# First stage of a four-stage graph and mixture-of-experts layer in a new order on all engines, with four unread products per group

## What was changed

The first stage's lists of all five engines are put in another order, and its PSUM banks are assigned anew; the waits that guard the banks follow. The rotary products, the sums `qr`/`kr` and `v` of a group now come in the same iteration as its projections instead of the next one; the expert weights' split (`wh_`, `wl_`) comes one and two iterations earlier. The unread products become four per iteration instead of six, with other waits, and stop after iteration NG. The depth is four iterations instead of five. The four small weight loads move from the SP queue to the ACT queue, and `wq_raw` comes first on the SP queue. The weights' preparation on DVE stands behind the first group's `xn` instead of ahead of it. 18 unread products follow the first stage on TensorE, and 11, 10 and 2 stand in the first group of the third stage. The changed bank waits inside the product functions are left out here.

```diff
-            B_DEG, B_GNNT, B_GNN, B_HT, B_V = 6, 0, 2, 2, 1
-            B_PQ, B_PQS, B_PK, B_PKS = 7, 3, 0, 1
-            B_PRT, B_Y = (2, 3), (4, 5)
-            B_YT, B_WO, B_F2T, B_LOGITS, B_RANK = 6, 5, 1, 1, 7
-            DEEP = 5
+            B_DEG, B_GNNT, B_GNN, B_HT, B_V = 7, 2, 0, 2, 3
+            B_PQ, B_PQS, B_PK, B_PKS = 2, 7, 4, 5
+            B_PRT, B_Y = (6, 7), (0, 1)
+            B_YT, B_WO, B_F2T, B_LOGITS, B_RANK = 7, 1, 0, 3, 2
+            DEEP = 4
...
-            router = Steps(sem("router"), "carb lg top topi topf oh sel rk ohr ssum slotf dtop slot keep car")
+            router = Steps(sem("router"), "lg top topi topf oh carb sel rk ohr slotf slot keep ssum dtop car")
...
-                    for dst, src in ((gw[:, :], gnn0_w), (gb[:, :], gnn0_b.partition_broadcast(P)),
-                                     (ln[:, 0:1], ln1), (ln[:, 1:2], ln2), (wo_sb[:, :], wo), (rw[:, :], router0),
-                                     (wq_raw[:, :], wqkv)):
+                    for dst, src in ((wq_raw[:, :], wqkv), (rw[:, :], router0), (wo_sb[:, :], wo)):
...
                     def body(g, p):
                         rstd0(g[0])
-                        qr(g[1])
-                        kr(g[1])
+                        sc(1, g[3], p[3])
+                        sc(2, g[3], p[3])
+                        sc(3, g[3], p[3])
                         rms(g[2])
-                        sc(3, g[3], p[3])
                         sc(4, g[3], p[3])
+                        rstd1(g[0])
                         sc(5, g[3], p[3])
                         sc(6, g[3], p[3])
                         sc(7, g[3], p[3])
-                        rstd1(g[0])
                         sc(0, g[2], p[2])
-                        sc(1, g[2], p[2])
-                        sc(2, g[2], p[2])
+                        qr(g[0])
+                        kr(g[0])
                     sweep2(pool, body)
...
+                    for dst, src in ((gw[:, :], gnn0_w), (gb[:, :], gnn0_b.partition_broadcast(P)), (ln[:, 0:1], ln1), (ln[:, 1:2], ln2)):
+                        act.dma_start(dst, src).then_inc(ld_w, 16)
                     S.preload_act_table(ACT.Exp)
...
                         tT_(g[0])
-                        etop_(g[3])
+                        vd(g[1])
+                        exp(g[1])
+                        hp_(g[0])
+                        prTc(g[1])
+                        hi(g[0])
                         flat_(g[2], p[2])
-                        exp(g[1])
-                        vd(g[1])
-                        prTc(g[1])
-                        hp_(g[0])
-                        hi(g[0])
+                        etop_(g[2])
+                        f_(g[0])
+                        wh_(g[0])
                         yTc(g[1])
-                        f_(g[0])
                         ssq(g[1])
                         f2Tc(g[1])
-                        wh_(g[1])
                     sweep2(act, body)
...
                         st0(g[0])
                         mv0(g[0])
                         var0(g[0])
+                        f2_(g[2])
+                        xn_(g[0])
                         if first(g[0]):
                             weights()
-                        qc(g[1])
-                        qs(g[1])
-                        ks(g[1])
-                        kc(g[1])
-                        f2_(g[2])
-                        car(g[3])
-                        xn_(g[0])
+                        mask(g[1])
                         ssv_(g[2])
-                        carb(g[2])
-                        mask(g[1])
                         max_(g[1])
+                        z_(g[3])
                         nmax(g[1])
-                        lg_(g[2])
+                        den_(g[3])
                         x1_(g[0])
-                        top_(g[2])
-                        topi_(g[2])
-                        topf_(g[2])
                         st1(g[0])
                         mv1(g[0])
+                        var1(g[0])
+                        car(g[3])
+                        lg_(g[2])
+                        degc(g[0])
+                        top_(g[2])
+                        rec_(g[3])
+                        topi_(g[2])
+                        nmr_(g[0])
+                        topf_(g[2])
                         oh_(g[2])
-                        var1(g[0])
+                        carb(g[2])
                         sel_(g[2])
-                        degc(g[0])
-                        nmr_(g[0])
+                        base(g[2])
+                        wl_(g[2])
                         rk(g[2])
                         ohr_(g[2])
+                        slotf_(g[2])
+                        slot(g[2], p[2])
                         ssum(g[2])
-                        z_(g[3])
-                        slotf_(g[2])
-                        base(g[2])
+                        lo(g[0])
                         dtop_(g[2])
-                        slot(g[2], p[2])
-                        den_(g[3])
-                        rec_(g[3])
+                        gate(g[3])
                         rden_(g[1])
                         yn_(g[1])
-                        gate(g[3])
-                        lo(g[0])
-                        wl_(g[4])
+                        qs(g[0])
+                        qc(g[0])
+                        ks(g[0])
+                        kc(g[0])
                     sweep2(dve, body)
...
+                    def warm3(g):
+                        if exists(g + 3):
+                            pe.wait_ge(at["degc"], g + 4)
+                        elif exists(g + 2):
+                            pe.wait_ge(at["mask"], g + 3)
+                        elif exists(g + 1):
+                            pe.wait_ge(at["yTc"], g + 2)
+                        T.matmul(banks[7][:, 0:2 * P], ident, cst[:, 0:2 * P], start=True, stop=True)
+
                     def warm0(g):
+                        if exists(g + 1):
+                            pe.wait_ge(router.sem, router.at("lg", g + 1))
+                        elif exists(g + 2):
+                            pe.wait_ge(at["vd"], g + 3)
+                        T.matmul(banks[3][:, 0:2 * P], ident, cst[:, 0:2 * P], start=True, stop=True)
+
+                    def warm2(g):
+                        if exists(g - 1):
+                            pe.wait_ge(at["mask"], g)
+                        T.matmul(banks[5][:, 0:2 * P], ident, cst[:, 0:2 * P], start=True, stop=True)
+
+                    def warm1(g):
                         if exists(g):
-                            pe.wait_ge(at["tT"], g + 1)
-                        elif exists(g - 1):
-                            pe.wait_ge(at["kc"], g)
-                        T.matmul(banks[0][:, 0:2 * P], ident, cst[:, 0:2 * P], start=True, stop=True)
-
-                    def warm1(g):
-                        T.matmul(banks[0][:, 0:2 * P], ident, cst[:, 0:2 * P], start=True, stop=True)
-
-                    def warm2(g):
-                        T.matmul(banks[0][:, 0:2 * P], ident, cst[:, 0:2 * P], start=True, stop=True)
-
-                    def warm3(g):
-                        T.matmul(banks[0][:, 0:2 * P], ident, cst[:, 0:2 * P], start=True, stop=True)
-
-                    def warm4(g):
-                        if exists(g - 1):
-                            pe.wait_ge(at["rden"], g)
-                            pe.wait_ge(at["yn"], g)
-                        T.matmul(banks[4][:, 0:2 * P], ident, cst[:, 0:2 * P], start=True, stop=True)
-
-                    def warm5(g):
-                        T.matmul(banks[4][:, 0:2 * P], ident, cst[:, 0:2 * P], start=True, stop=True)
+                            pe.wait_ge(at["f2"], g + 1)
+                        T.matmul(banks[1][:, 0:2 * P], ident, cst[:, 0:2 * P], start=True, stop=True)
+                    def filling(i):
+                        return not isinstance(i, int) or i < NG + 1
+
                     def body(g, i):
                         gnnT(g[0])
+                        gnn(g[0])
+                        deg_(g[0])
                         logits(g[2])
-                        gnn(g[0])
-                        v(g[1])
-                        deg_(g[0])
+                        if filling(i):
+                            warm3(i - 3)
+                        if filling(i):
+                            warm0(i - 3)
+                        if filling(i):
+                            warm2(i - 0)
                         prT_(g[1])
                         rank(g[2])
-                        warm0(i - 0)
-                        warm1(i - 0)
+                        if filling(i):
+                            warm1(i - 2)
+                        hT(g[0])
                         y(g[1])
-                        hT(g[0])
-                        yT_(g[1])
-                        warm2(i - 0)
-                        warm3(i - 0)
```

(76 more changed lines are left out.)

## The computation

```python
x = x + _L0_gnn_ref(_layernorm(x), adj, L0_gnn_weight, L0_gnn_bias)   # adj @ (x @ w) + b
x = x + _L0_ffn_ref(_layernorm(x), ...)   # causal attention over 64 nodes, 4 heads; then router, top 2 of 8 experts
x = x + _L1_gnn_ref(_layernorm(x), adj, L1_gnn_weight, L1_gnn_bias)   # adj normalised by degree
x = x + _L1_ffn_ref(_layernorm(x), ...)   # router, top 2 of 6 experts, three linear maps each
```

## The kernel as it stood

| | before |
|---|---|
| median of 3 runs | 1079.95 us (1079.74 to 1080.63) |
| profiled execution, its own time | 1079.03 us |
| span of the profiled execution | 1077.2 us |
| PE busy | 951.2 us (88%) |
| DVE busy | 720.7 us (67%) |
| ACT busy | 575.6 us (53%) |
| POOL busy | 462.5 us (43%) |
| mean granted clock of TensorE | 0.937 |
| 200 to 225 us: PE, DVE, ACT, POOL busy | 22.82, 19.17, 16.94, 16.34 us |
| 400 to 425 us: PE busy, granted clock | 16.03 us, 0.73 |

### Profiler output for the unedited kernel

How to read it: one execution, slowest core, us unless ns; L and a number is a source line. 1 busy time by engine, 2 the same in 40 slices (tenths; PEclk the granted TensorE clock), 3 DMA queues, 4 the chain that set the end, 5 groups by cost and what they waited for, 6 DMA issues and landing times.

```text
span 1077.2 us, 26463 instructions
## 1 busy us (share of the span) xinstructions
PE 951.2 (88%) x6717; PEld 749.0 (70%) x6718; DVE 720.7 (67%) x3045; ACT 575.6 (53%) x1499; POOL 462.5 (43%) x459
## 2 busy tenths in 40 slices
PE   3897888888888768999999999906999999999998
PEld 3776777767676657999999999904555555555564
DVE  2777777777777655555555555427888888888864
ACT  1576666766666614555555555502555555555564
POOL 1356666656666569000000000065665665665510
PEclk9899898989989878999999999957999999999999
DMA  4311111111111013222122222111433433433332
GB/s 167 103 30 46 43 47 35 44 41 39 46 37 34 22 57 103 59 66 61 58 66 61 60 64 61 51 49 43 149 101 102 164 104 100 149 123 100 110 125 79
DMA packets 87453, 80.79 MB, mean 75 GB/s; under 512 B 26766, under 2 KB 80416, under 8 KB 85104
## 3 DMA queue, kind: packets, MB, share of 16 engines
q1 hardware_dynamic: 78048, 61.86, 18.1%
q0 software_dynamic: 8784, 18.16, 5.6%
q10 hardware_dynamic: 576, 0.26, 0.1%
HBM read 57.50 MB, written 22.74 MB: 74 GB/s over the span
## 4 chain that ended last, share of the span: by engine, by line
PE 41%; issue 9%; POOL 7%; DVE 2%; DMA 1%; ACT 1%; POOLq 0%; DVEq 0%; SPq 0%; ACTq 0%
PE bank L1927 12%; PE bank L1912 9%; POOL expert_rows L1416 5%; PE bank L1935 4%; PE bank L2051 4%; PE bank L2043 3%; PE bank L2019 3%; PE bank L1919 1%; PE bank L1960 1%; POOL rs_c L1434 1%; PE bank L1949 1%; DMA gate_bc<-gates_dram 1%; PE bank L1986 1%; PE bank L1977 1%; POOL xb_c L1426 1%
## 5 line engine op out<-in xcount | busy, mean ns | idle before, releaser
L1416 POOL DMA_INDIRECT expert_rows<-slots_out,slot_c x128 | 140.7, 1099 | 34.8 <-issue 34.8
L1584 DVE TENSOR_TENSOR prod<-bank,act 128x342 f32<-128x342 f32 x136 | 70.1, 515 | 115.5 <-ACT act L1467 115.4
L360 POOL DMA_INDIRECT slots_in<-flat,slot_now x128 | 128.1, 1001 | 42.9 <-issue 42.9
L1912 PE MATMUL bank<-w_sb,prodT 128*128 x816 | 119.6, 283 | 0.7 <-DVE ys L1590 0.6
L1415 POOL TENSOR_TENSOR spare_c<-mhalf 128x1 f32<-128x1 f32 x16 | 3.0, 187 | 272.3 <-DMA slots_out<-ys 272.3
L1467 ACT ACTIVATE act<-bank 128x342 f32<-128x342 f32 x136 | 62.1, 457 | 95.9 <-PE bank L1927 95.9
L1912 PEld LDWEIGHTS bank<-w_sb,prodT 128*128 128x128 f32 x816 | 101.5, 191 | 7.6 <-issue 2.7
L1927 PE MATMUL bank<-w_hi,xT_hi 128*128 x272 | 99.5, 366 | 0.0
L2043 PE MATMUL bank<-h,ew 128*128 128x512 f32 x192 | 96.7, 600 | 0.0
L1927 PE MATMUL bank<-w_hi,xT_lo 128*128 x272 | 87.6, 322 | 0.0
L1927 PE MATMUL bank<-w_lo,xT_hi 128*128 x272 | 87.3, 321 | 0.0
(11 more groups left out here) (280 smaller groups left out, 2515.6 us busy)
## 6 DMA issues: line engine op xcount, KB each, us to landing
gate_bc<-gates_dram SPq DMA_DIRECT2D x16, 1536.0 KB
xs<-slots_in SPq DMA_DIRECT2D x136, 64.0 KB, 1.7
slots_out<-ys SPq DMA_DIRECT2D x68, 128.0 KB, 1.8
base_all<-in_x SPq DMA_DIRECT2D x16, 256.0 KB, 2.7
out<-ob SPq DMA_DIRECT2D x16, 256.0 KB
w_lo<-in_w SPq DMA_DIRECT2D x1, 2736.0 KB, 11.6
adjt<-in_adj_t SPq DMA_DIRECT2D x32, 64.0 KB, 2.3
slots_in<-flat,slot_now POOLq DMA_INDIRECT x128
```

The lines of the kernel that those rows point to most:

```text
L360: G.indirect_dma_start(out=slots_in, out_offset=bass.IndirectOffsetOnAxis(ap=slot_now[p][:, n:n + 1], axis=0), in_=flat[p][:, n // 2, :], ...
L1416: G.indirect_dma_start(out=rows[p][:, n, :], out_offset=None, in_=slots_out, in_offset=bass.IndirectOffsetOnAxis(ap=slot_now[p][:, n:n + 1 ...
L1584: V.tensor_tensor(prod[:, u % 2, 0:HIDP], banks[3 + u % 2][:, 0:HIDP], act1[:, u % 2, :], ALU.mult).then_inc(prod_done, 1)
L1912: last = T.matmul(banks[7][:, 0:C], prodT[:, u % 2, n * P:(n + 1) * P], w2_sb[:, bass.ds(e * (KC * C) + n * C, C)], start=n == 0, stop=n = ...
```

## On the chip

Change in run time: +3.4%.

The change made the kernel slower: 1117.99 us (median of 8 runs, 1111.12 to 1121.01) against 1080.99 us (8 runs, 1079.74 to 1083.34) for the kernel before in the same comparison, a ratio of 1.0335 [1.031, 1.036]. The profiled execution took 1113.67 us with a span of 1111.4 us, 34.2 us longer than the span before.

What follows compares the result with a forecast made beforehand. The first stage's loop through all engines, 21.7 us a group with no engine full, was taken to bound the second's start. Start 5, period 10 and clock 4 us sum to 19 us, making 1061 us, range 1038 to 1077 us.

Steps and rivals of the forecast that it cites:

- The start: Kernel start: normalised input ready near 7.3 us, only weight loads can hold TensorE's first product; 5 us off the span.
- Values ahead of the exponentials, normalisation right behind them, 2 us off the chain: First stage's loop, ACT: copying values before the exponentials and normalising right behind them takes some 2 us off that chain.
- following the new lists with the same durations gives a period of about 21 us: First stage's loop: reordered engine lists with unchanged durations cut the 21.7 us period by 0.7 us, 10 us over 15 periods.
- The unread products between the stages: Between stages: they warm TensorE's clock for the first blocks, estimated from the 0.73 granted around 400 us; 4 us together.
- The named way to the other side: First stage's loop: sums, normalised input, mask, exponentials in one line; period 22.5 us, time 1083 us; slower overall 0.11.

## Review

### Why the prediction was wrong

**The main cause.** The new order has POOL issue three indirect scatters right behind the scores, beside the transpose of `f` and the graph product of the next group. While it does, the signals by which those products release other engines come late: 3.41, 3.40 and 1.93 us behind the products' recorded ends (medians). All three stand on the loop's path, so DVE and ACT wait, TensorE stands idle for some 3 us per group (223.25 to 226.37 in the one shown, 37.1 us in 13 groups), and its granted clock falls to 1.2 GHz, so that the next products run slower (2.07 us for 1.16). The 15 periods from the first group's rank product (one per group, of `carry_b`) to the last one's took 361.9 us instead of 321.2, 24.1 instead of 21.4 us each: 40.7 us lost, while all the rest of the kernel gained 6.5. With those three scatters left out the period was 20.1 us at a clock of 0.97 and those three signals were on time. With the scatters moved elsewhere in POOL's list, other signals beside them came up to 4.7 us late and the period was 23.6 us, though the clock was 0.90. With the scatters in place and six more unread products in TensorE's gap the clock stayed at 0.98 and the period was 22.4 us: of the 4.0 us between 24.1 and 20.1, keeping the clock up gives back 1.7, and 2.3 stay while the signals are late. How the rest divides is less firm: with the six products in both kernels, leaving the scatters out gave 0.8 us (22.4 to 21.6), as the six then cost time themselves.

The Trainium skill, "Perfetto Trace Analysis", section "Tensor Engine Instruction (MATMUL, LD_WEIGHTS)", says that TensorE's reported end is computed from the instruction's size, and that the semaphore update follows only when PSUM has acknowledged the writes. The trace agrees that the two can lie apart: the scores' recorded end was 221.00 us and their signal 224.41. The computed end is not what was off: with the three scatters left out, the same products' signals rose 0.01 us behind it.

**The start: right in mechanism, 3.9 us instead of 5.** The forecast had the first product wait for the normalised input, freed from the weights' preparation. That input came 4.95 us sooner, but then the load of the output weights held TensorE until 9.19 us, where the first product had started at 13.12. The forecast had named the loads and given them no time. How much of the 3.9 us reached the span no run separates: the first group's scores ended 4.5 us sooner (29.0 us for 33.5), at its rank product 0.6 us was left, and the new order moved both.

**"Values ahead of the exponentials, normalisation right behind them, 2 us off the chain": right about the order, not about the loop.** After, the normalisation starts 2.40 us behind the exponentials' end (206.45 to 208.85), where it was 3.94 us (214.72 to 218.66): 1.5 us less. But the 1.38 us in which ACT stood idle before its copy of the values, and which the forecast counted as a matter of order, were ended by "remote", by no engine's instruction, at 216.09, 3.5 us behind the end of the product that ACT waited for (212.60). It was a late signal already. The forecast read the row and didn't ask what "remote" stood for.

**The step that failed: "following the new lists with the same durations gives a period of about 21 us".** It took a product's recorded end for the moment at which its users may go on. As pure order the step was sound, even cautious, since without the three scatters the same lists gave 20.1 us. But before, the late signals were those of the value and degree products and of DVE's second variance, by which ACT and DVE stood idle for some 1.4 and 1.6 us a group; after, they are those of the scores, the transpose and the graph product, each of them on the path. The position of POOL's scatters against the products was not part of the reckoning at all.

**The unread products between the stages: 4 us forecast for a warmer clock at the first blocks, and that clock did not rise.** The size came out near by luck: from the last rank product to the first gather of the third stage the kernel is 5.0 us shorter, but 4.8 of that lie ahead of the first block's product, at the end of the first stage. The 18 unread products ended 5.1 us before that product, the first blocks ran at a clock of 0.50 as before, and from there to the first gather only 0.2 us was gained. What shortened the end of the first stage no run separated; before, unread products stood for 13.3 us between the last rank product and the loop's closing product, and after, that distance is 3.6 us. In the third stage, right behind its unread products, the first graph product took 1.13 us for 2.05, and that stage is 0.9 us shorter. Within the loop the four unread products made no clear difference: without them the period was 24.16 us.

**The named way to the other side** was a loop of 22.5 us, through sums, input, mask and exponentials in one line, for 1083 us. The mask and the exponentials did come late, but behind late signals and not behind that line: with the three scatters left out the mask followed the input at once and the period was 20.1 us. The loop's growth was three times as large (by the cast of `carry_b` that the forecast went by, 2.4 us against 0.8). A chance of 0.84 for faster rested on durations alone, with no term for a signal.

### What to carry to other kernels

When a wait is ended by something that no instruction's end explains, look at when the semaphore rose against the recorded end of what raises it, before counting that idle time as a matter of order. Where POOL issues indirect scatters in a row, keep products whose users are on the critical path away from them, or expect their signals up to some 3.5 us late, as here. Unread products that keep the clock up paid here only inside a gap that was there anyway; the same six saved 1.7 us per group or cost 1.5. The 18 behind the first stage ended 5.1 us before the next product, and the clock of the blocks that followed was 0.50 all the same.

### What the hardware showed that was not expected

- Signals of finished work came up to 4.7 us late while POOL issued indirect scatters, mostly TensorE's, before the change also DVE's (1.60 us). In the iterations shown they came out within 0.2 to 0.8 us of each other around the end of the row of scatters: after, at 224.41, 225.13 and 225.22 us, with the last scatter at 223.60 to 224.57; before, four signals between 215.99 and 216.18 us, with the last scatter at 214.13 to 215.10. What holds them is not settled. Three additions on POOL in the scatters' place held none; a busy TensorE didn't help; other products beside scatters of the same loop had signals on time; and in the third stage, where POOL issues indirect gathers, the products of which the trace holds every signal, five in each group, had them 0.01 us behind their ends. No run changed the scatters' size, their queue or their direction.
- DVE's normalised input took 2.63 us beside three POOL additions of 128x400, and 1.11 us without them. The Trainium skill, "SBUF — State Buffer", section "SBUF: two separate sides", says that VectorE and GpSimd share a port pair which one of them holds for a whole instruction while the other waits; this measurement agrees with it, and no run tells which instruction held it.
- TensorE's granted clock went from 1.00 to 0.50 within an idle gap of 3.1 us, and the graph weights' product then took 2.07 us where it takes 1.16 at the full clock.
